# Graph layer on 100,000 nodes: Pool's scatters and gathers of the edge part issued by turns instead of four and four

## The chip, the cores and the metric

One core of a Trainium2 chip. The metric is the device time in microseconds (us), lower is better. The core has five engines, each with its own instruction stream: TensorE (PE), VectorE (DVE), ScalarE (ACT), Pool (GpSimd) and SP, which only issues DMAs here. Engines wait for each other on semaphores, and DMAs raise a semaphore by 16 when they have landed.

## What is computed

The inputs are x (100,000 nodes of 256 numbers, float32), 25,000 edges (src, dst) with src sorted by dst in the list as given, and the two 256x256 layers w1, b1 and w2, b2 of one MLP.

```
mlp(h) = relu(h @ w1 + b1) @ w2 + b2
msgs   = mlp(x[dst])                        # one message for each edge
agg    = segment_sum(msgs, src, 100000)     # summed at the edge's source node
out    = layernorm(x + mlp(x + agg))        # over the 256 numbers, eps 1e-5
```

## The kernel before

The work has two parts. The **node part** runs over 196 groups of 512 nodes. For each it computes mlp(x), stores the result in DRAM as `messages` (a message depends on the node dst alone), and writes layernorm(x + mlp(x)) to `out`, which is right for every node that is no edge's source. Beside it the edges are sorted by src, and their indices are laid out as columns of 128: `read_idx` (the source node), `dst_idx` (whose message) and `out_idx` (the row of `out`; an edge that isn't the last of its source gets an index beyond the table, and its row is dropped by the bounds check).

The **edge part** runs over 49 groups (EG) of 512 sorted edges, each in four tiles of 128 (J = 4). For group t, Pool gathers four tiles of `messages` by `dst_idx` into a buffer `md` (eight of them, four in the space of `xtt`; L337 to L342). TensorE transposes them (L431), VectorE forms the running sum over edges of one source with a scan (L750) and adds it to the transposed x of the source (L763). Then come the two layers on TensorE (L425, L443) with splits into high and low parts on ScalarE and VectorE, the add of x into `ys` on VectorE (L730, four buffers, NY = 4), the row statistics (L674, L678), the scale (L683, L685), the normalization on ScalarE (L510), and at last four scatters of the tiles of `ys` by Pool into `out` (L327).

The order on each engine is written out by hand, as a pipeline by loop index. In VectorE's and ScalarE's loop i the add of ys is that of group i - 2 and the normalization that of group i - 3; TensorE transposes the messages of group i + 2 in its loop i. In Pool's loop (L317) turn i scatters group m = i - 9 (BEHIND = 9) and then gathers group i. So turns 0 to 8 only gather, turns 9 to 48 scatter four tiles and gather four, and turns 49 to 57 only scatter. Behind each indirect DMA Pool sets one column of `spacer` with a memset (`between`, L308 to L311).

Pool's waits in a turn are two: for the normalization of group m, ahead of the first scatter (`e_norm`, L324), and for the transposes of group i - 8, which set its `md` buffer free, ahead of the first gather (`e_turned`, L335). Who waits for Pool's DMAs: VectorE's add of ys of group m + 4, for all four scatters of group m, as it writes the same buffer (`e_stored`):

```
dve.wait_ge(e_stored[n], 16 * J * (m // NY))
dve.tensor_tensor(ys[:, n, :, :], out_ps[:], xs[:, slot_of(m), :, :], ALU.add).then_inc(e_y, 1)
```

TensorE's transposes wait for the four gathers of their group (L428). SP's `load_edge(i)` (L211), which brings x of the sources of group i (`xs`, L222) and the row of equal-source flags, waits for the gathers of group i - 3 (L215) and for the add of ys of group i - 8 (L220).

Of the kernel before, what the change touches and what calls it, by code (L numbers as in the profile page):

```python
# [12 lines left out]
J = 4  # L13
# [3 lines left out]
def gnn_kernel(nc, x, xt, src, dst, w1, w2, b1, b2, out):  # L17
    N, D = x.shape
# [3 lines left out]
    EG = ET // J  # L22
# [18 lines left out]
    with ExitStack() as ctx:  # L41
        def sb(name, shape, dt=F32):
            return ctx.enter_context(nc.sbuf_tensor(name, shape, dt))

        def sem(name):
            return ctx.enter_context(nc.semaphore(name))
# [8 lines left out]
        NT, NX, NY, NV, NM, ND, NB = 6, 8, 4, 3, 4, 8, 3  # L55
# [23 lines left out]
        edge_idx, read_idx, out_idx = (sb(n, [P, ET], I32) for n in ("edge_idx", "read_idx", "out_idx"))  # L79
# [7 lines left out]
        ys = sb("ys", [P, NY, J, D])  # L87
# [30 lines left out]
        def tiles_by(g):  # L118

            return max(0, min(ET, -(-(g - STAGE) * ET // (NG - STAGE))))  # L120
# [5 lines left out]
        def md_of(i):  # L126

            n = i % ND
            return (md, n) if n < 4 else (more_md, n - 4)
# [30 lines left out]
        e_stored = [sem(f"e_stored{n}") for n in range(NY)]  # L160
# [19 lines left out]
        def by_scalar(m):  # L180

            return J if m >= NG - 2 else 2

        def uses(n, slot, slots):

            return len(range(slot, n, slots))
# [76 lines left out]
        @block.gpsimd  # L263
        def _(pool):
            pool.memset(prev_col[:], -1.0)
            pool.memset(next_col[:], -1.0)
            pool.memset(src_q[:], 0).then_inc(s_pads, 1)
            pool.memset(keys[:], FILL)
            pool.iota(number[:], pattern=[[1, QE]], base=0, channel_multiplier=QE)
            pool.iota(lane[:], pattern=[[0, 1]], base=0, channel_multiplier=1)  # L270
            pool.memset(onesf[:], 1.0)
            pool.memset(eps[:], EPS)
            pool.memset(b2zero[:], 0.0)
            pool.memset(ident[:], 0.0).then_inc(s_const, 1)
            pool.wait_ge(s_const, 1)
            pool.affine_select(out=ident[:], in_=ident[:], compare_op=ALU.not_equal, fill=1.0, base=0,
                               pattern=[[-1, P]], channel_multiplier=1).then_inc(s_const, 1)

            def find_dst(t):
                pool.indirect_dma_start(dst_idx[:, t:t + 1], None, dst,  # L280
                                        bass.IndirectOffsetOnAxis(ap=edge_idx[:, t:t + 1], axis=0)).then_inc(p_dst, 16)

            def fetch_source(t):
                i, j = t // J, t % J
                if i >= NB and j == 0:
                    pool.wait_ge(p_stored[i % NB], 16 * (i // NB))
                pool.indirect_dma_start(xg[:, i % NB, j, :], None, x,  # L287
                                        bass.IndirectOffsetOnAxis(ap=read_idx[:, t:t + 1], axis=0)).then_inc(
                                            p_x[i % NB], 16)

            for g in range(NG + 3):
                if g == STAGE + 1:
                    pool.wait_ge(s_indices, 1)
                for t in range(tiles_by(g - 1), tiles_by(g)):
                    fetch_source(t)
                m = g - 3
                if 0 <= m < NG - 2:
                    pool.wait_ge(n_shift, m + 1)
                    for j in range(by_scalar(m), J):
                        last = pool.tensor_scalar(ys[:, m % NY, j, :], ys[:, m % NY, j, :], rstd[:, m % 3, j:j + 1],  # L300
                                                  shift[:, m % 3, j:j + 1], ALU.mult, ALU.add)
                    last.then_inc(n_norm_p, 1)
                for t in range(tiles_by(g - 1), tiles_by(g)):
                    find_dst(t)

            written = [0]

            def between():  # L308

                written[0] += 1  # L310
                pool.memset(spacer[:, written[0] - 1:written[0]], 0.0)  # L311

            pool.wait_ge(p_dst, 16 * ET)
            pool.wait_ge(s_indices, 2)
            for n in range(NV):
                pool.wait_ge(n_sent[n], 16 * uses(NG, n, NV))
            for i in range(EG + BEHIND):  # L317
                m = i - BEHIND
                if m >= 0:
                    if m == 0:  # L320
                        for n in range(NY):
                            pool.wait_ge(n_stored[n], 16 * uses(NG, n, NY))
                    n = m % NY
                    pool.wait_ge(e_norm, m + 1)  # L324
                    for j in range(J):
                        t = m * J + j
                        pool.indirect_dma_start(  # L327
                            out, bass.IndirectOffsetOnAxis(ap=out_idx[:, t:t + 1], axis=0),
                            ys[:, n, j, :], None, bounds_check=N - 1, oob_is_err=False).then_inc(e_stored[n], 16)
                        between()  # L330
                if i < EG:
                    n = i % ND
                    into, at = md_of(i)
                    if i >= ND:
                        pool.wait_ge(e_turned, i - ND + 1)  # L335
                    elif i == 4:
                        pool.wait_ge(n_low, NG)  # L337
                    for j in range(J):
                        t = i * J + j
                        pool.indirect_dma_start(  # L340
                            into[:, at, j, :], None, messages,
                            bass.IndirectOffsetOnAxis(ap=dst_idx[:, t:t + 1], axis=0)).then_inc(e_md[n], 16)  # L342
                        between()
            for n in range(NY):
                pool.wait_ge(e_stored[n], 16 * J * uses(EG, n, NY))
# [463 lines left out]
```

## Time and profile before

| what | us |
|---|---|
| time, median of 3 runs | 1778.61 |
| the 3 runs | 1778.61, 1777.96, 1783.06 |
| time of the profiled execution | 1778.15 |
| its span | 1776.4 |
| TensorE (PE) busy | 1628.3 |
| VectorE (DVE) busy | 1573.1 |
| ScalarE (ACT) busy | 1337.5 |
| Pool busy | 1195.6 |

The span runs from the first to the last instruction of the profiled execution; 1.75 us of its time lie around the span. Busy times count an engine's instructions, not its waits and not the issue between them. The edge part takes the last quarter of the span: the first gather starts at 1255.46 us, the first scatter at 1306.48 and the last at 1764.63 us from the span's start. In the views, a row of the order of time gives start, duration, engine, line and operation with what it writes and reads, and in brackets the idle time of the engine ahead of it with what ended it ("issue": nothing that the profile shows). A DMA_INDIRECT row of Pool is the time that Pool takes to issue it; its data land later.

### The profile page before, as it was taken

The numbers are of one execution on the slowest core, as the hardware profiler recorded it, in microseconds if no ns is written. First come the engines' busy times: TensorE is split into PE (matmuls) and PEld (weight loads), VectorE is DVE, ScalarE is ACT, GpSimd is POOL, SyncE is SP. The second block draws the span as 40 slices with busy tenths as digits, with TensorE's granted clock in tenths as the row PEclk, the third lists the DMA queues.
The fourth block names the chain that finished last, engine by engine and source line by source line (L and its number), as shares of the span: only waits on it lengthen the run. The fifth ranks groups of instructions, "written<-read, shape, count | busy, mean of one in ns | idle before, by whom it ended". The sixth has DMA issues, their size and how long they took to land.

```text
span 1776.4 us, 32184 instructions
## 1 busy us (share of the span) xinstructions
PE 1628.3 (92%) x10618; PEld 1464.5 (82%) x10618; DVE 1573.1 (89%) x3634; ACT 1337.5 (75%) x2015; POOL 1195.6 (67%) x1579
## 2 busy tenths in 40 slices
PE   6999999999999999999999999999598888888883
PEld 5888888888999999999999989998488787777773
DVE  8999999988888888888888888888599988888893
ACT  5887888888888888888888888888356655555553
POOL 1332322377777777777777777777678888888886
PEclk9999999999999999999999999999799999999997
DMA  7999899999999999999999999998755555555531
GB/s 278 314 310 315 304 322 318 314 364 394 401 406 403 405 406 401 402 406 399 404 405 402 402 399 403 399 404 319 266 173 185 176 180 174 169 176 178 169 114 69
DMA packets 169534, 551.84 MB, mean 311 GB/s; under 512 B 31002, under 2 KB 31338, under 8 KB 169368
## 3 DMA queue, kind: packets, MB, share of 16 engines
q1 hardware_dynamic: 134872, 475.46, 71.0%
q0 software_dynamic: 34496, 74.32, 13.1%
q8 instruction: 85, 1.39, 0.3%
q14 instruction: 81, 0.66, 0.1%
HBM read 295.93 MB, written 256.64 MB: 311 GB/s over the span
## 4 chain that ended last, share of the span: by engine, by line
PE 53%; DVE 19%; POOL 14%; issue 9%; DMA 3%; ACT 1%; POOLq 0%; SPq 0%; DVEq 0%
PE out_ps L360 25%; PE hid_ps L351 24%; POOL out_dram L327 6%; PE out_ps L358 4%; DVE stats L674 4%; DVE ys L702 3%; POOL xtt L340 3%; POOL md L340 3%; DMA out_dram<-ys 2%; DVE keys L533 2%; POOL spacer L311 1%; DVE xtt L750 1%; DVE xtl L736 1%; DVE hl L756 1%; DVE mv L678 1%
## 5 line engine op out<-in xcount | busy, mean ns | idle before, releaser
L300 POOL TENSOR_SCALAR ys<-ys,rstd,shift 128x256 f32<-128x256 f32 x388 | 388.8, 1008 | 381.2 <-DVE shift L685 381.1
L360 PE MATMUL out_ps<-w2l,hh 128*128 128x256 f32 x1960 | 555.8, 284 | 0.0
L360 PE MATMUL out_ps<-w2h,hl 128*128 128x256 f32 x1960 | 555.0, 283 | 0.0
L360 PE MATMUL out_ps<-w2h,hh 128*128 128x256 f32 x1960 | 554.0, 283 | 0.0
L351 PE MATMUL hid_ps<-xth,w1h 128*128 128x512 f32 x980 | 389.6, 398 | 18.6 <-DVE xtl L593 15.7
L351 PE MATMUL hid_ps<-xth,w1l 128*128 128x512 f32 x980 | 389.8, 398 | 0.0
L351 PE MATMUL hid_ps<-xtl,w1h 128*128 128x512 f32 x980 | 389.4, 397 | 0.0
L360 PEld LDWEIGHTS out_ps<-w2h,hh 128*128 128x128 f32 x1960 | 374.4, 191 | 3.7
L360 PEld LDWEIGHTS out_ps<-w2h,hl 128*128 128x128 f32 x1960 | 374.5, 191 | 0.0
L360 PEld LDWEIGHTS out_ps<-w2l,hh 128*128 128x128 f32 x1960 | 373.6, 191 | 0.0
L674 DVE BATCH_NORM_STATS2 stats<-ys 128x6 f32<-128x256 f32 x980 | 342.5, 412 | 0.5
L465 ACT ACTIVATE hid_ps<-hid_ps,b1c 128x512 f32<-128x512 f32 x392 | 259.3, 662 | 96.2 <-PE hid_ps L351 96.1
L702 DVE TENSOR_TENSOR ys<-out_ps,xs 128x1024 f32<-128x1024 f32 x196 | 239.5, 1222 | 94.5 <-ACT ms L461 81.3
L358 PE MATMUL out_ps<-b2parts,ones 128*128 128x256 f32 x980 | 284.4, 290 | 12.9 <-DVE ys L702 6.0
L593 DVE TENSOR_TENSOR xtl<-xtt,xth 128x1024 fp32r<-128x1024 f32 x196 | 240.3, 1226 | 0.3 <-PE hid_ps L351 0.3
L461 ACT COPY ms<-out_ps 128x1024 f32<-128x1024 f32 x196 | 198.7, 1014 | 54.7 <-PE out_ps L360 53.7
L694 DVE TENSOR_TENSOR hl<-hid_ps,hh 128x1024 fp32r<-128x1024 f32 x196 | 235.1, 1199 | 3.0 <-DVE turned L533 1.5
L351 PEld LDWEIGHTS hid_ps<-xth,w1h 128*128 128x128 f32 x980 | 185.5, 189 | 53.4 <-issue 17.2
L287 POOL DMA_INDIRECT xg<-in_x_dram,read_idx x196 | 185.6, 947 | 59.6 <-issue 59.6
L327 POOL DMA_INDIRECT out_dram<-ys,out_idx x196 | 195.2, 996 | 45.0 <-issue 34.8
L358 PEld LDWEIGHTS out_ps<-b2parts,ones 128*128 128x128 f32 x980 | 188.1, 192 | 41.4 <-issue 31.9
L351 PEld LDWEIGHTS hid_ps<-xtl,w1h 128*128 128x128 f32 x980 | 185.0, 189 | 43.4
(94 smaller groups left out, 2392.9 us busy)
## 6 DMA issues: line engine op xcount, KB each, us to landing
xtt<-in_xt_dram SPq DMA_DIRECT2D x196, 512.0 KB, 10.1
messages<-ms SPq DMA_DIRECT2D x196, 512.0 KB, 8.1
xs<-in_x_dram SPq DMA_DIRECT2D x195, 512.0 KB, 7.0
out_dram<-ys SPq DMA_DIRECT2D x195, 512.0 KB, 8.7
sources<-xg SPq DMA_DIRECT2D x49, 512.0 KB, 9.3
xs<-sources SPq DMA_DIRECT2D x49, 512.0 KB, 3.6
same<-same_row SPq DMA_DIRECT2D x49, 256.0 KB, 4.0
xg<-in_x_dram,read_idx POOLq DMA_INDIRECT x196, 6.3
```

The source lines that it names most:

```text
L287: pool.indirect_dma_start(xg[:, i % NB, j, :], None, x, bass.IndirectOffsetOnAxis(ap=read_idx[:, t:t + 1], axis=0)).then_inc(p_x[i % NB], 16)
L300: last = pool.tensor_scalar(ys[:, m % NY, j, :], ys[:, m % NY, j, :], rstd[:, m % 3, j:j + 1], shift[:, m % 3, j:j + 1], ALU.mult, ALU.add)
L327: pool.indirect_dma_start(out, bass.IndirectOffsetOnAxis(ap=out_idx[:, t:t + 1], axis=0), ys[:, n, j, :], None, bounds_check=N - 1, oob_is ...
L351: done = nc.tensor.matmul(to[:, m, :], w[:, k, m * P:(m + 1) * P], v[:, n, k, :], start=(at == 0), stop=(at == len(parts) - 1))
L358: nc.tensor.matmul(out_ps[:, j, :], ones[:], b2parts[:], start=True, stop=False)
L360: done = nc.tensor.matmul(out_ps[:, j, :], v[:, n, k, j * P:(j + 1) * P], w[:, k, :], start=False, stop=(at == len(parts) - 1))
L461: nc.scalar.copy(ms[:, m % NV, :, :], out_ps[:]).then_inc(n_msg, 1)
L465: nc.scalar.activation(node_hid_ps[g % 2][:, m, :], node_hid_ps[g % 2][:, m, :], ACT.Relu, bias=b1c[:, m:m + 1]).then_inc(n_relu, 1)
L593: dve.tensor_tensor(xtl[:, j % 2, :, :], xtt[:, j % NT, :, :], xth[:, j % 3, :, :].bitcast(F32), ALU.subtract).then_inc(n_low, 1)
L674: last = dve.bn_stats(stats[:, m % 2, j, :], ys[:, m % NY, j, :])
L694: dve.tensor_tensor(hl[:, k % 2, :, :], node_hid_ps[k % 2][:], hh[:, k % 2, :, :].bitcast(F32), ALU.subtract).then_inc(n_hl, 1)
L702: dve.tensor_tensor(ys[:, m % NY, :, :], out_ps[:], xs[:, m % NX, :, :], ALU.add).then_inc(n_y, 1)
```

## The change

In each turn of Pool's loop the two runs of four become one loop over j: scatter j of group m, then gather j of group i. Both waits stand ahead of this loop, that for the normalization first. Turns that only gather or only scatter issue the same as before. Data, indices, buffers, semaphores and their counts, and the memset behind each DMA stay; a column of `spacer` now belongs to another DMA, and nothing reads it.

```diff
@@ -320,14 +320,7 @@
                     if m == 0:
                         for n in range(NY):
                             pool.wait_ge(n_stored[n], 16 * uses(NG, n, NY))
-                    n = m % NY
                     pool.wait_ge(e_norm, m + 1)
-                    for j in range(J):
-                        t = m * J + j
-                        pool.indirect_dma_start(
-                            out, bass.IndirectOffsetOnAxis(ap=out_idx[:, t:t + 1], axis=0),
-                            ys[:, n, j, :], None, bounds_check=N - 1, oob_is_err=False).then_inc(e_stored[n], 16)
-                        between()
                 if i < EG:
                     n = i % ND
                     into, at = md_of(i)
@@ -335,7 +328,14 @@
                         pool.wait_ge(e_turned, i - ND + 1)
                     elif i == 4:
                         pool.wait_ge(n_low, NG)
-                    for j in range(J):
+                for j in range(J):
+                    if m >= 0:
+                        t = m * J + j
+                        pool.indirect_dma_start(
+                            out, bass.IndirectOffsetOnAxis(ap=out_idx[:, t:t + 1], axis=0),
+                            ys[:, m % NY, j, :], None, bounds_check=N - 1, oob_is_err=False).then_inc(e_stored[m % NY], 16)
+                        between()
+                    if i < EG:
                         t = i * J + j
                         pool.indirect_dma_start(
                             into[:, at, j, :], None, messages,
```

## Rows read from the trace of the kernel before

**Rows 1.** Windows: busy us and count of PE, PEld, DVE, ACT, POOL; clock, DMA share, GB/s.
```profile
1500.00:1550.00 50.00, 40.49 (x265) 37.13 (x266) 42.99 (x79) 25.57 (x43) 42.57 (x79) 0.93 0.56 175
```
**Rows 2.** The chain of waits from 1330 to 1780 us, shares by line.
```profile
by line: POOL out_dram L327 25.2%; issue 14.2%; POOL xtt L340 11.8%; POOL md L340 10.2%; POOL spacer L311 5.7%; DVE stats L674 3.5%; DVE xtt L750 3.2%; DVE xtl L736 3.2%; DVE hl L756 3.0%; DMA out_dram<-ys,out_idx 2.8%; DVE ys L730 2.8%; DV
```
**Rows 3.** Pool in order of time, one turn (m = 38, i = 47).
```profile
1697.18 1.02 POOL L327 DMA_INDIRECT out_dram<-ys,out_idx  x1 [0.19 <-issue]
...
1698.50 1.00 POOL L327 DMA_INDIRECT out_dram<-ys,out_idx  x1 [0.18 <-issue]
...
1699.81 0.98 POOL L327 DMA_INDIRECT out_dram<-ys,out_idx  x1 [0.19 <-issue]
...
1701.10 0.98 POOL L327 DMA_INDIRECT out_dram<-ys,out_idx  x1 [0.19 <-issue]
...
1702.38 0.99 POOL L340 DMA_INDIRECT xtt<-messages,dst_idx  x1 [0.19 <-issue]
...
1703.68 0.97 POOL L340 DMA_INDIRECT xtt<-messages,dst_idx  x1 [0.19 <-issue]
...
1704.95 0.95 POOL L340 DMA_INDIRECT xtt<-messages,dst_idx  x1 [0.19 <-issue]
...
1706.20 0.95 POOL L340 DMA_INDIRECT xtt<-messages,dst_idx  x1 [0.19 <-issue]
```
**Rows 4.** Pool in order of time: first scatter, first and fourth of m = 39, first of m = 40.
```profile
1306.48 1.03 POOL L327 DMA_INDIRECT out_dram<-ys,out_idx  x1 [6.21 <-ACT ys L510]
...
1707.45 1.02 POOL L327 DMA_INDIRECT out_dram<-ys,out_idx  x1 [0.19 <-issue]
...
1711.38 0.98 POOL L327 DMA_INDIRECT out_dram<-ys,out_idx  x1 [0.19 <-issue]
...
1717.73 1.02 POOL L327 DMA_INDIRECT out_dram<-ys,out_idx  x1 [0.19 <-issue]
```
**Rows 5.** VectorE in order of time: ys adds of groups 4, 41, 42, 43, 44.
```profile
1327.10 1.21 DVE L730 TENSOR_TENSOR ys<-out_ps,xs 128x1024 f32<-128x1024 f32 x1
...
1694.55 1.23 DVE L730 TENSOR_TENSOR ys<-out_ps,xs 128x1024 f32<-128x1024 f32 x1 [0.69 <-DMA out_dram<-ys,out_idx]
...
1703.61 1.22 DVE L730 TENSOR_TENSOR ys<-out_ps,xs 128x1024 f32<-128x1024 f32 x1
...
1713.90 1.22 DVE L730 TENSOR_TENSOR ys<-out_ps,xs 128x1024 f32<-128x1024 f32 x1 [1.29 <-DMA out_dram<-ys,out_idx]
...
1724.11 1.22 DVE L730 TENSOR_TENSOR ys<-out_ps,xs 128x1024 f32<-128x1024 f32 x1 [1.21 <-DMA out_dram<-ys,out_idx]
```
**Rows 6.** Who waited for whom, 1390 to 1740 us: total, times, longest us.
```profile
DVE ys L730 <- DMA out_dram<-ys,out_idx: 36.9, 30, 2.7
```
**Rows 7.** Pool in order of time: first, last of 36 gathers; first, last of 12 scatters.
```profile
1255.46 0.94 POOL L340 DMA_INDIRECT md<-messages,dst_idx  x1 [7.79 <-DMA messages<-ms]
...
1299.21 0.95 POOL L340 DMA_INDIRECT md<-messages,dst_idx  x1 [0.19 <-issue]
...
1722.94 0.99 POOL L327 DMA_INDIRECT out_dram<-ys,out_idx  x1 [0.19 <-issue]
...
1737.12 0.98 POOL L327 DMA_INDIRECT out_dram<-ys,out_idx  x1 [0.19 <-issue]
```
**Rows 8.** Pool in order of time, node part: two gathers right behind a tensor_scalar.
```profile
911.16 0.98 POOL L280 DMA_INDIRECT dst_idx<-in_dst_dram,edge_idx  x1 [0.16 <-issue]
912.45 0.94 POOL L280 DMA_INDIRECT dst_idx<-in_dst_dram,edge_idx  x1 [0.31 <-issue]
```
**Rows 9.** ScalarE in order of time: normalization of group 40.
```profile
1697.22 2.08 ACT L510 ACTIVATE ys<-ys,shift,rstd 128x256 f32<-128x256 f32 x4
```
**Rows 10.** Pool in order of time: fourth scatter of m = 37, first of m = 44.
```profile
1690.82 0.99 POOL L327 DMA_INDIRECT out_dram<-ys,out_idx  x1 [0.19 <-issue]
...
1739.11 0.98 POOL L327 DMA_INDIRECT out_dram<-ys,out_idx  x1 [0.89 <-ACT ys L510]
```
**Rows 11.** DMA issues of the page: count, KB each, median us to landing.
```profile
xs<-sources SPq DMA_DIRECT2D x49, 512.0 KB, 3.6
```

## The prediction

> **What bounds the kernel now.** I began with the windows view, 50 us of the edge part [rows 1]: VectorE is busy 42.99 us, Pool 42.57, TensorE 40.49. Nothing at 85% looks like a bound, so the next view is the chain of waits of the edge part [rows 2]: scatters, gathers and spacers of Pool and their issue gaps are more than half of it. Then Pool's own order of time, one whole turn of its loop, m = 38 [rows 3]: eight indirect DMAs, each with 0.18 or 0.19 us idle ahead of it that is put down to issue alone, with a short spacer between them. Pool waits for nobody; the missing 15% is issue between its instructions. From the first scatter at 1306.48 (the 6.21 us idle before it are Pool's last real wait ahead of the tail) to the first scatter of m = 40 at 1717.73 [rows 4] lie 40 such turns: (1717.73 - 1306.48) / 40 = 10.281 us each.
>
> VectorE's loop could go faster: between ys adds that wait for nothing lie 1703.61 - 1694.55 = 9.06 us [rows 5]. It is held to Pool's pace by the four ys buffers: the add of group m + 4 waits until the scatters of group m have landed, 36.9 us in 30 waits [rows 6]. So **Pool's issue rate sets the edge part**, and what counts is what the new order does to the time of one turn, and to what happens after the last turn.
>
> **What the order of the DMAs costs today.** The same turn holds the number on which the case rests. Start to start, the four scatters take 1.32, 1.31, 1.29 and 1.28 us, the four gathers 1.30, 1.27, 1.25 and 1.25 [rows 3, 4]. Pure runs show the floor: 36 gathers in a row, 1255.46 to 1299.21, 43.75 / 35 = 1.250 us; 12 scatters in a row, 1722.94 to 1737.12, 14.18 / 11 = 1.289 us [rows 7]. So the first DMA after a change of kind costs 0.031 (scatter) or 0.050 us (gather) above its floor, the second 0.02, the third nothing. One turn: 4 x (1.289 + 1.250) = 10.156, and 0.125 for two changes of kind, together 10.281. This price isn't traffic: the first scatter of all, after 6.21 us idle, took 1.03 us [rows 4], as dear as any, with the last gather long issued. Nor is it the wait at the head of a turn: later first scatters of a group, which have that wait too, run at the floor [rows 7]. It looks like a state of Pool that goes with the kind of work: after a tensor_scalar the next DMA takes 0.98 us and the one behind it 0.94 [rows 8].
>
> **The change, part by part.**
> 1. *Removed or added work:* none. Scatters, gathers, spacers, their data and semaphores are as many as before: 0.
> 2. *Changes of kind:* from two in a turn to eight. No row shows strict alternation, so it is bounded. Below: if Pool keeps both kinds at hand, every DMA is at its floor, 10.156, or -0.125 us a turn. Above: if no DMA gets a neighbour of its kind and each pays both the first's and the second's price, a pair costs 1.341 + 1.320 = 2.661, a turn 10.64, or +0.363. I take the nearest row: every DMA follows one of the other kind, as the first of a run does, so it costs what that costs: 1.32 + 1.30 = 2.62 a pair, 10.48 a turn, **+0.199 us**. 39 turns lie ahead of the point that sets the tail (S0 of m = 39): 39 x 0.199 = **+7.8 us**.
> 3. *The last scatter moves back.* S3 is the fourth DMA of a turn now, 1711.38 - 1707.45 = 3.93 us after S0 [rows 4]; it becomes the seventh, 3 x 2.62 = 7.86 us. All through the loop that is hidden: the normalization of group 40 starts at 1697.22 and takes 2.08 us, ended 1699.30 [rows 9], and its scatter starts at 1717.73, 18.4 us later; the compute loop slides back by 3.9 us against Pool and leaves 14.5. Early on there is more room: the add of group 4, the first that needs a scatter, starts at 1327.10 [rows 5], and S3 of group 0 would begin at 1306.48 + 7.86 = 1314.34.
> 4. *The tail.* After the last gather only scatters are left, Pool becomes quicker than compute, and at S0 of group 44 waits for its normalization (0.89 us idle [rows 10]); here the cover of part 3 is gone. Today: S0(39) 1707.45, its S3 landed and the add of group 43 at 1713.90 (2.52 us after S3 began), the next add at 1724.11, held by S3(40) [rows 5]: S0(39) + 16.66. Then: 7.86 + 2.52 + one free VectorE loop of 9.06 = 19.44 after S0(39). Difference **+2.8 us**, carried through VectorE's loop and the normalizations to the last scatter. If a landing is as late as S3(37)'s (1690.82 to 1694.55, 3.73 us [rows 5, 10]), 1.2 us more.
> 5. *Waits merged:* the first scatter now also stands behind the gather's wait for transposes of group i - 8. Those run four compute loops ahead of the normalization for which the scatter waits anyway: 0. Gathers now stand behind the scatters' wait only as they did. The last gather stays last in the turn, so SP's queue, where the loads of sources wait for gathers, sees it only by the longer turn; the loads that wait there for a ys add slide by 3.9 us, take 3.6 us to land [rows 11], and are read four compute loops later: 0.
>
> Sum: +7.8 + 2.8 = **+10.6 us**. The profiled execution's span is 1776.4, its time 1778.15 us, 1.75 around it; that makes 1788.7. The median shown is 1778.61, 0.46 above; from there it is **1789 us**, +0.6%. A difference under 0.3%, 5.3 us, can't be told from no change.
>
> **The rivals.**
> A. *Half the price.* If the excess belongs half to the last DMA and half to the one before it, alternation pays what the second of a run pays: 1.31 + 1.27 = 2.58 a pair, 10.32 a turn, 39 x 0.039 = +1.5, tail +2.7: 1782.8, no change that can be told, or just over. For it: the second of each run does cost 0.02. Against: after a tensor_scalar the second is at its floor at once [rows 8].
> B. *Both prices on each* (the upper bound): 39 x 0.363 = +14.2, tail +2.9: 1795.7. For it: recovery takes two DMAs, which alternation never gives.
> C. *Not slower: both kinds stay at hand.* Place: each DMA of the turn; price: 39 x -0.125 = -4.9, tail +2.5: 1776.3, no change. It decides from a pair of 2.55 us down, where what the turns gain, 39 x (10.281 - 10.2), pays for the tail. Against: a turn is only eight DMAs long, the same two kinds come round 40 times, and they're still cold at each change.
> D. *Scatter and gather overlap inside Pool.* If one half of a scatter's issue ran beside the other half of a gather's, each DMA could come as far under its floor as a change now puts it over: 1.258 + 1.200 = 2.458 a pair, -0.449 x 39 = -17.5, tail +2.3: 1763.4. Against: at each change of kind this overlap would exist today, and there the interval rises, to 1.32 and 1.30 [rows 3]. The Trainium skill, GPSIMD Engine Reference, section When to use GPSIMD, has a rule that speaks for it: a DMA of Pool is made by a pair of its cores, one writing the read descriptors and one the write descriptors. By that rule two kinds with opposite halves would fit into each other; the trace doesn't bear it out at a single change.
> That the change doesn't do what it says is no case: Pool issues in the order of the program, with nothing that plans it anew.
>
> **How the numbers follow.** The forecast gets 0.46: nearest row, and the state that it needs comes twice in each of the 40 turns. A 0.20, B 0.14, C 0.13, D 0.07. Slower: 0.46 + 0.14 and 0.05 of A, where a late landing lifts it over 5.3 us = 0.65. Same: the rest of A and C = 0.28. Faster: D = 0.07. The range runs from just under C to just over B, 1775.5 to 1797, and leaves out D and the outer edge of B; the forecast's own, with both landings, is 1786 to 1792.
>
> **What would show it.** Pool's order of time after the change: scatter at 1.02, gather at 0.99 us by turns, pairs of 2.62, turns of 10.48, no idle but issue. Pairs of 2.54 are C, 2.58 A, 2.66 B, less than 2.54 D. S3 7.9 us behind S0; the ys adds still wait for landings in nearly every loop; no wait of Pool for a normalization before the tail, and there some 3 us at S0 of group 44. A Pool that waits for normalizations within the loop, or ys adds that wait for nothing, would make the whole argument wrong.

## The result, and the profile after

The changed kernel takes 1789.6 us (median of 10 runs, 1785.38 to 1790.92) against 1778.95 us of the kernel before (median of 10 runs). The two medians lie 10.65 us apart; the ratio of the two sets of runs is 1.0054, 95% interval [1.0043, 1.0064], which is slower by 9.6 us, 7.6 to 11.4. The profiled execution took 1790.74 us with a span of 1789.0.

First the windows view of the changed kernel, the stretch of [rows 1], with the same columns:

```profile
1500.00:1550.00 50.00, 43.18 (x280) 39.19 (x280) 42.53 (x80) 26.39 (x44) 42.67 (x79) 0.93 0.55 174
```

Pool is busy as long as before (42.67 us for 42.57) and the clock is the same, so this view doesn't show what the turns lost. Pool in order of time does, one turn (m = 18) and the first scatter of the next; it answers to [rows 3]:

```profile
1497.72 1.02 POOL L334 DMA_INDIRECT out_dram<-ys,out_idx  x1 [0.19 <-issue]
...
1499.05 0.97 POOL L340 DMA_INDIRECT md<-messages,dst_idx  x1 [0.19 <-issue]
...
1500.33 1.02 POOL L334 DMA_INDIRECT out_dram<-ys,out_idx  x1 [0.19 <-issue]
...
1501.65 0.98 POOL L340 DMA_INDIRECT md<-messages,dst_idx  x1 [0.18 <-issue]
...
1502.93 1.02 POOL L334 DMA_INDIRECT out_dram<-ys,out_idx  x1 [0.19 <-issue]
...
1504.25 0.98 POOL L340 DMA_INDIRECT md<-messages,dst_idx  x1 [0.18 <-issue]
...
1505.54 1.02 POOL L334 DMA_INDIRECT out_dram<-ys,out_idx  x1 [0.19 <-issue]
...
1506.86 0.98 POOL L340 DMA_INDIRECT md<-messages,dst_idx  x1 [0.18 <-issue]
...
1508.14 1.02 POOL L334 DMA_INDIRECT out_dram<-ys,out_idx  x1 [0.19 <-issue]
```

Every scatter now takes 1.02 us, as only the first of four did, and every gather 0.97 or 0.98, where the last two of four took 0.95. Start to start that is 1.32 or 1.33 and 1.28 or 1.29 us, and the turn takes 1508.14 - 1497.72 = 10.42. The idle time ahead of each is still issue alone. VectorE still waits for Pool, as before [rows 6]; who waited for whom, 1390 to 1750 us:

```profile
DVE ys L730 <- DMA out_dram<-ys,out_idx: 45.5, 33, 2.4
```

Then the frame of the edge part, from the same view: first scatter, first and last scatter of group 39, first of groups 40, 44 and 47, the last of all [rows 4, 10]:

```profile
1310.09 1.03 POOL L334 DMA_INDIRECT out_dram<-ys,out_idx  x1 [7.16 <-issue]
...
1716.57 1.02 POOL L334 DMA_INDIRECT out_dram<-ys,out_idx  x1 [0.19 <-issue]
...
1724.39 1.02 POOL L334 DMA_INDIRECT out_dram<-ys,out_idx  x1 [0.19 <-issue]
...
1726.99 1.02 POOL L334 DMA_INDIRECT out_dram<-ys,out_idx  x1 [0.19 <-issue]
...
1751.01 0.98 POOL L334 DMA_INDIRECT out_dram<-ys,out_idx  x1 [3.51 <-ACT ys L510]
...
1768.20 0.98 POOL L334 DMA_INDIRECT out_dram<-ys,out_idx  x1 [0.87 <-ACT ys L510]
...
1777.23 0.98 POOL L334 DMA_INDIRECT out_dram<-ys,out_idx  x1 [0.19 <-issue]
```

The 7.16 us ahead of the first scatter stand where Pool waited 6.21 us for a normalization before; here the view names no releaser. 40 turns take 1726.99 - 1310.09 = 416.90 us, 10.4225 each: +0.141 us a turn, 5.65 in all. From the first scatter of group 40 to the last of all it is 50.24 us; before it was 1764.63 - 1717.73 = 46.90, so +3.34. The rest of the difference between the two profiled spans, 12.6 us, lies ahead of the first scatter: 1310.09 against 1306.48, +3.61, in a part that the change doesn't touch. In the seven experiments below the first scatter starts between 1306.14 and 1308.98 us, so that part drifts by some us from run to run; why it was latest here isn't shown. The edge part itself lost 5.65 + 3.34 = 9.0 us, inside the interval of the timed runs.

The ys adds of VectorE in the tail, groups 43, 44, 45 and 48 [rows 5]:

```profile
1727.05 1.22 DVE L730 TENSOR_TENSOR ys<-out_ps,xs 128x1024 f32<-128x1024 f32 x1 [1.53 <-DMA out_dram<-ys,out_idx]
...
1735.96 1.21 DVE L730 TENSOR_TENSOR ys<-out_ps,xs 128x1024 f32<-128x1024 f32 x1
...
1744.91 1.21 DVE L730 TENSOR_TENSOR ys<-out_ps,xs 128x1024 f32<-128x1024 f32 x1
...
1763.79 1.23 DVE L730 TENSOR_TENSOR ys<-out_ps,xs 128x1024 f32<-128x1024 f32 x1 [3.25 <-PE out_ps L360]
```

The add of group 43 still waits for a landing, that of 44 no longer does: it is held by VectorE's own loop, 8.91 us, as the prediction had it (with 9.06). It lies 1735.96 - 1726.99 = 8.97 us behind the first scatter of group 40, before 6.38: +2.6. The other 0.7 us came at the very end, from somewhere else. The windows view of the stretch between the last two adds (columns as in [rows 1]; the eighth is the granted clock), first the changed kernel, then the kernel before:

```profile
1757.30:1763.80 6.50, 5.08 (x28) 4.89 (x28) 3.18 (x14) 2.56 (x6) 5.55 (x11) 0.74 0.21 73
```

```profile
1745.40:1750.40 5.00, 3.54 (x28) 3.36 (x28) 3.22 (x14) 2.57 (x6) 4.29 (x8) 1.00 0.20 71
```

The same 28 matmuls took TensorE 5.08 us instead of 3.54, as its clock was granted at 0.74 on the mean of the stretch, part of it at the lower of the two levels, 1.2 GHz. The last add comes 1.5 us later, and Pool waits 0.87 us at group 47, where it had waited for nothing; of the 1.5 us, 0.7 reach the last scatter. The same fall, a last step of 6.41 to 6.45 us between adds in place of 4.91 or 4.92, stands in six of the nine profiles (changed, twos, last scatter behind, rows dropped, gather bounds, eights) and not in three (before, last turn apart, ten ahead). With one profile of each, that these 0.7 us belong to the change isn't shown.

### The profile page after: what moved, and what is told of

The parts are those of the page before. It is cut to its first block, busy times and chain, and to the rows that moved or that the text cites. A ratio compares the mean times of both kernels' runs of the same rounds, so it can differ in the third digit from the quotient of the medians.

```text
span 1789.0 us, 32224 instructions
## 1 busy us (share of the span) xinstructions
PE 1635.2 (91%) x10618; PEld 1469.4 (82%) x10618; DVE 1573.1 (88%) x3634; ACT 1340.3 (75%) x2015; POOL 1203.6 (67%) x1579
## 2 busy tenths in 40 slices
DMA packets 169534, 551.84 MB, mean 308 GB/s; under 512 B 31002, under 2 KB 31338, under 8 KB 169368
## 4 chain that ended last, share of the span: by engine, by line
PE 48%; POOL 20%; DVE 15%; issue 9%; DMA 6%; ACT 1%; SPq 0%; POOLq 0%; DVEq 0%
PE out_ps L360 23%; PE hid_ps L351 21%; POOL out_dram L334 9%; DMA out_dram<-ys 5%; POOL xtt L340 4%; POOL md L340 4%; PE out_ps L358 4%; DVE ys L702 4%; DVE stats L674 4%; POOL spacer L311 2%; DVE keys L533 2%; DVE mv L678 1%; DVE xtt L750 1%; DVE turned L533 1%; DVE hl L694 1%
```

## The experiments

Each experiment changes only Pool's loop. In the diffs `scatter(m, j)` and `gather(i, j)` issue one DMA and its spacer as in the kernel before, and `before_scatters(m)` and `before_gathers(i)` hold the waits that stand there (`e_norm`; `e_turned`). "Turn" is the time from the first scatter of all to that of group 40, over 40; "tail" the time from there to the last scatter.

| kernel | first scatter, us | turn, us | tail, us | ratio to before, 95% |
|---|---|---|---|---|
| before | 1306.48 | 10.281 | 46.90 | 1 |
| changed | 1310.09 | 10.423 | 50.24 | 1.0054 [1.0043, 1.0064] |
| twos | 1306.74 | 10.400 | 48.78 | 1.0030 [1.0019, 1.0041] |
| last scatter behind | 1306.58 | 10.283 | 51.97 | 1.0019 [1.0010, 1.0028] |
| last turn apart | 1308.52 | 10.413 | 48.68 | 1.0029 [1.0018, 1.0039] |
| rows dropped | 1308.98 | 10.416 | 50.75 | one run, 1789.58 us |
| gather bounds | 1306.99 | 10.589 | 50.03 | one run, 1794.08 us |

**Twos.** Four changes of kind in a turn.

```diff
-                for j in range(J):
-                    if m >= 0:
-                        scatter(m, j)
-                    if i < EG:
-                        gather(i, j)
+                for h in (0, 2):
+                    if m >= 0:
+                        scatter(m, h)
+                        scatter(m, h + 1)
+                    if i < EG:
+                        gather(i, h)
+                        gather(i, h + 1)
```

> Each turn issues two scatters, two gathers, two scatters, two gathers: four changes of kind, between the two of the kernel before and the eight of the changed kernel. Theory (Pool pays for the kind of the DMAs ahead): per run of two, 0.03 + 0.02 us for scatters and 0.03 to 0.05 + 0.02 for gathers, so a turn of 10.36 to 10.40 us (before 10.28, changed 10.42); the fourth scatter begins 6.5 us after the first, which moves the tail by +1.3; in all +4 to +6 us on the kernel before. Rival, one price for each change and nothing for the second DMA: 10.28 to 10.32 us a turn, +1.5 to +3 us. Rival, traffic of both kinds in flight together: as in the changed kernel, 10.42 us a turn, +7 us.

Measured: 10.400 us a turn, at the upper end of the first theory, and +5.3 us (3.4 to 7.3). Pool in order of time, two runs:

```profile
1514.73 1.02 POOL L319 DMA_INDIRECT out_dram<-ys,out_idx  x1 [0.19 <-issue]
...
1516.06 1.00 POOL L319 DMA_INDIRECT out_dram<-ys,out_idx  x1 [0.18 <-issue]
...
1517.36 0.98 POOL L327 DMA_INDIRECT xtt<-messages,dst_idx  x1 [0.19 <-issue]
...
1518.65 0.97 POOL L327 DMA_INDIRECT xtt<-messages,dst_idx  x1 [0.19 <-issue]
...
1519.93 1.02 POOL L319 DMA_INDIRECT out_dram<-ys,out_idx  x1 [0.19 <-issue]
```

The first and the second of each run take what the first and the second of a run of four take, 1.33 and 1.30, 1.29 and 1.28. One price per change, nothing for the second, is refuted: 10.400 is far from 10.32. The rival of traffic, with 10.42, isn't ruled out by this turn; the rows dropped below decide on it. With this run the intervals of all orders can be set side by side: start-to-start means (number of cases), taken from the starts in Pool's order of time, by the place of a DMA in its run.

| place in its run | scatter | gather |
|---|---|---|
| third or later (before) | 1.289 (111) | 1.251 (111) |
| second (before) | 1.307 (41) | 1.274 (40) |
| second (twos) | 1.307 (81) | 1.273 (80) |
| first, behind four or more of the other kind (before) | 1.328 (41) | 1.293 (40) |
| first, behind two of the other kind (twos) | 1.328 (80) | 1.292 (80) |
| first, behind one of the other kind (changed) | 1.324 (160) | 1.281 (159) |

So a run of two or more costs 0.057 us above the floor for scatters and 0.065 for gathers, however long it is, and a run of one 0.035 and 0.030. A turn pays 0.12 us with fours, 0.24 with twos and 0.26 with ones: the step from twos to strict turns costs hardly anything, as there are twice as many changes at about half the price.

**Last scatter behind.** The late last scatter alone, with no more changes of kind.

```diff
                 if m >= 0:
                     before_scatters(m)
-                    for j in range(J):
+                    for j in range(J - 1):
                         scatter(m, j)
                 if i < EG:
                     before_gathers(i)
                     for j in range(J):
                         gather(i, j)
+                if m >= 0:
+                    scatter(m, J - 1)
```

> Order of the kernel before, but the fourth scatter of a group goes behind the four gathers, next to the first scatters of the following group: still two changes of kind in a turn, and the fourth scatter 5 us later. Theory (a late last scatter is hidden in the loop and costs only in the tail): turns of 10.28 us, the ys adds slide back by 5 us against Pool, Pool waits for no normalization within the loop, and the last scatter of all comes 3.9 us later after the first scatter of group 40 than before (46.9 us): +3.9 us, up to +4.6 if TensorE's clock falls in the last group as it did in the changed kernel. Rival (the late landing itself slows the loop and was part of what the turns lost): turns of 10.33 us or more, +6 us or more.

Measured: 10.283 us a turn, unchanged, and +3.4 us (1.8 to 5.0). Pool's order of time around group 40:

```profile
1716.58 1.02 POOL L319 DMA_INDIRECT out_dram<-ys,out_idx  x1 [0.19 <-issue]
...
1717.91 1.00 POOL L319 DMA_INDIRECT out_dram<-ys,out_idx  x1 [0.19 <-issue]
```

The first of these is the last scatter of group 39, dear as the first behind four gathers, the second the first scatter of group 40. The add of group 44 starts at 1728.05, 10.14 us behind the latter, 3.8 later than before; 3.9 was expected. The full tail grew by 5.07, more than the 4.6 expected at most, and the clock fell at two places: two steps between adds of the tail, 1728.05 to 1737.59 and 1750.02 to 1756.45, are 9.54 and 6.43 us where they were 8.90 and 4.92 before. The granted clock was 0.81 in the step ahead of the first of them (1719.13 to 1728.05) and 0.73 in the second. The loop hides a scatter that is 5 us late; the tail doesn't.

**Last turn apart.** The changed kernel, but its last turn with both kinds is issued four and four.

```diff
+                if i == EG - 1:
+                    for j in range(J):
+                        scatter(m, j)
+                    for j in range(J):
+                        gather(i, j)
+                    continue
                 for j in range(J):
                     if m >= 0:
                         scatter(m, j)
                     if i < EG:
                         gather(i, j)
```

> The changed kernel, but the last turn that has both kinds (scatters of group 39, gathers of group 48) issues four and four. Theory: 39 turns stay at 10.42 us, and the whole tail term goes, as the fourth scatter of group 39 is early again: from the first scatter of group 40 to the last of all 46.9 us as before, +5.5 us on the kernel before, some 3 us less than the changed kernel. Rival (the tail is lost to something else, the late compute loop or the clock): the tail stays at 50 us and the time that of the changed kernel.

Measured: a tail of 48.68 us, neither the 46.9 of the theory nor the 50 of the rival; +5.0 us in time (3.2 to 6.9). VectorE's adds of groups 42 to 44:

```profile
1714.71 1.22 DVE L747 TENSOR_TENSOR ys<-out_ps,xs 128x1024 f32<-128x1024 f32 x1 [1.44 <-DMA out_dram<-ys,out_idx]
...
1723.62 1.21 DVE L747 TENSOR_TENSOR ys<-out_ps,xs 128x1024 f32<-128x1024 f32 x1
...
1733.15 1.21 DVE L747 TENSOR_TENSOR ys<-out_ps,xs 128x1024 f32<-128x1024 f32 x1
```

The expectation was wrong, and these rows say how. The scatters of group 39 are early again, and the add of group 43 no longer waits for them; but it comes a loop, 8.91 us, behind the add of group 42, which was still held by a late landing. The compute loop had slid back by some 4 us against Pool over the whole part (the add of group 43 starts 10.48 us behind the first scatter of group 39 in the changed kernel, 6.45 before), and one turn of four and four lets it gain only some 1.4 us (10.28 against 8.91). The next step takes 9.53 us, with TensorE busy all the time at a clock of 1.00, after a step (1714.71 to 1723.62) with a granted clock of 0.81; the step behind the free one is 8.95 us in the changed kernel. So the tail term is a backlog of compute, which is the cause that the rival named, and not the lateness of one scatter: making that one early repaid 1.6 of 3.3 us. That the time came near the 5.5 us expected is luck, as the profiled edge part lost 7.05.

**Rows dropped.** The changed kernel with `bounds_check=1` on the scatters: nearly all rows of the edge part are not written.

```diff
-                            ys[:, m % NY, j, :], None, bounds_check=N - 1, ...
+                            ys[:, m % NY, j, :], None, bounds_check=1, ...
```

> The changed kernel with the scatters' bounds check at 1, so that nearly every row of the scatters is dropped and almost nothing is written to out by them: the normalized rows of the edge part are left out of the output. Theory (the price is Pool's own, by kind): in the alternating turns a scatter stays 0.03 us above the floor that the scatters of this kernel's own tail show, and a gather at 1.28 us against 1.25 in the first 36. Rival (traffic of scatters beside gathers slows the issue): both fall to their floors, a pair of the turn equals the sum of the two floors.

Measured: 10.416 us a turn, as in the changed kernel, with 22.7 MB less moved (529.15 for 551.84). Pool's order of time, by turns and then in the tail:

```profile
1514.72 1.02 POOL L334 DMA_INDIRECT out_dram<-ys,out_idx  x1 [0.19 <-issue]
...
1516.05 0.97 POOL L340 DMA_INDIRECT xtt<-messages,dst_idx  x1 [0.18 <-issue]
...
1517.33 1.02 POOL L334 DMA_INDIRECT out_dram<-ys,out_idx  x1 [0.19 <-issue]
...
1728.26 0.98 POOL L334 DMA_INDIRECT out_dram<-ys,out_idx  x1 [0.19 <-issue]
...
1739.86 0.98 POOL L334 DMA_INDIRECT out_dram<-ys,out_idx  x1 [0.19 <-issue]
```

Ten scatters lie from 1728.26 to 1739.86, 1.289 us from start to start: the same floor, and by turns the same 1.33 and 1.28 above the floors. The data that the scatters write have no part in the price; that rival falls.

**Gather bounds.** The changed kernel with a bounds check on the gathers too, which drops nothing.

```diff
                             into[:, at, j, :], None, messages,
-                            bass.IndirectOffsetOnAxis(ap=dst_idx[:, t:t + 1], axis=0)).then_inc(e_md[n], 16)
+                            bass.IndirectOffsetOnAxis(ap=dst_idx[:, t:t + 1], axis=0),
+                            bounds_check=NG * ROWS - 1, oob_is_err=False).then_inc(e_md[n], 16)
```

> The changed kernel with a bounds check on the gathers too, set so that no row is dropped; so both kinds of DMA now have the check, and differ in direction alone. Theory (the price goes with the direction): an alternating scatter stays at 1.32 us, and an alternating gather 0.03 us above the floor that the first 36 gathers of this run show, whatever the check adds to that floor (between 0 and the 0.04 us by which a scatter's floor is above a gather's). Rival (the price is that of the bounds check coming and going): a pair falls to the sum of both floors, some 2.54 to 2.58 us with no excess.

Pool's order of time, the first and last of the 36 gathers ahead of the first scatter, then a pair in the loop:

```profile
1255.08 1.02 POOL L340 DMA_INDIRECT md<-messages,dst_idx  x1 [7.80 <-DMA messages<-ms]
...
1300.70 1.00 POOL L340 DMA_INDIRECT md<-messages,dst_idx  x1 [0.19 <-issue]
...
1512.16 1.02 POOL L340 DMA_INDIRECT xtt<-messages,dst_idx  x1 [0.19 <-issue]
...
1513.48 1.02 POOL L334 DMA_INDIRECT out_dram<-ys,out_idx  x1 [0.19 <-issue]
...
1514.80 1.02 POOL L340 DMA_INDIRECT xtt<-messages,dst_idx  x1 [0.19 <-issue]
```

Measured: 10.589 us a turn. The check adds 0.05 us to the floor of a gather, more than the 0.04 expected at most: 45.62 / 35 = 1.303. A pair by turns takes 10.589 / 4 = 2.647 us, 0.055 above the floors (1.303 + 1.289); in the changed kernel it was 10.4225 / 4 - 2.539 = 0.067. By kind, the scatter starts the next DMA after 1.321 us, 0.03 above its floor as expected, the gather after 1.327, 0.02 above. Most of the price stays when both kinds have the check, so it goes mainly with the direction. A gather from another table, by another index tile, brings none: in the kernel before, the gather of a source row that starts at 913.70, right behind [rows 8], takes 0.95 us.

**Eights, and ten ahead.** Two kernels that go the other way. The first issues the scatters of two groups and then the gathers of two, with ten groups of gathers ahead of the first scatter; the second is the kernel before with `BEHIND = 10` alone.

```diff
+            AHEAD = BEHIND + 1
+            for i in range(AHEAD):
+                gathers(i)
+            for m in range(3):
+                scatters(m)
+                gathers(m + AHEAD)
+            for m in range(3, EG - AHEAD, 2):
+                scatters(m)
+                scatters(m + 1)
+                gathers(m + AHEAD)
+                gathers(m + 1 + AHEAD)
+            for m in range(EG - AHEAD, EG):
+                scatters(m)
```

> Ten groups of gathers ahead of the first scatter in place of nine, and from group 3 on the scatters of two groups and then the gathers of two groups, so one change of kind each way in two turns. Theory: a turn of 10.22 us on the mean of groups 3 to 38 (before 10.28), 2.3 us less in the loop, and the gathers that stand behind the scatters of group 39 in the kernel before are issued ahead of them, so the add of group 44 comes 1.3 us earlier after the first scatter of group 39: -3.6 us in all, -2.9 if TensorE's clock falls in the last group as in the changed kernel. Rival (the first DMA of a kind costs more, the more DMAs of the other kind went before): the first of a run of eight is dearer than the 1.33 and 1.29 us of a run of four, the turns stay at 10.25 us or more, and the gain is under 2.5 us.

> The kernel before with ten groups of gathers ahead of the first scatter: one turn with both kinds less (39), its gathers fall into Pool's idle time before the first scatter (6.2 us before, then some 1.2), the order within a turn stays. Theory: turns of 10.28 us, group 39's scatters come at the same time as before but with no gathers behind them, the add of group 44 waits for VectorE's loop instead of for the landing: -1.3 us, too little to tell in the time, to be seen in the profile. Rival (Pool's total work sets the end): the 5.1 us of that turn are gained in full.

Measured: eights 1775.03 us, ratio 0.9974 [0.9964, 0.9985], faster than both kernels: -4.7 us (2.7 to 6.4). Ten ahead 1778.19, ratio 0.9992 [0.9983, 1.0001]: no difference that can be told, so the 5.1 us of its rival are refuted. In its profile 39 turns take 400.72 us, 10.275 each, and the add of group 44 comes 15.34 us behind the first scatter of group 39, 1.3 earlier than before (16.66), as expected. Pool's order of time of the eights, end of one run of gathers, the first scatters behind it, and the first gathers of the next run:

```profile
1521.36 0.95 POOL L327 DMA_INDIRECT xtt<-messages,dst_idx  x1 [0.19 <-issue]
...
1522.61 1.01 POOL L319 DMA_INDIRECT out_dram<-ys,out_idx  x1 [0.19 <-issue]
...
1523.93 1.01 POOL L319 DMA_INDIRECT out_dram<-ys,out_idx  x1 [0.18 <-issue]
...
1525.24 0.98 POOL L319 DMA_INDIRECT out_dram<-ys,out_idx  x1 [0.19 <-issue]
...
1532.98 0.99 POOL L327 DMA_INDIRECT xtt<-messages,dst_idx  x1 [0.19 <-issue]
...
1534.27 0.96 POOL L327 DMA_INDIRECT xtt<-messages,dst_idx  x1 [0.19 <-issue]
```

The first behind eight takes 1.32 and 1.29 us, no more than behind two: what is lost in a change doesn't grow. The 39 turns take 1706.50 - 1307.88 = 398.62 us, 2.35 less than 39 of the kernel before, and the add of group 44 comes 1721.86 - 1706.50 = 15.36 us behind the first scatter of group 39, where it was 16.66: both as expected. In the profiled execution 1.4 of these 3.65 us were given back in the tail, 455.88 from first to last scatter against 458.15, where TensorE's clock fell again (0.81 in the stretch from 1713 to 1722, with 9.59 us for the step behind it, and 0.74 in the last group). So the profiled edge part gained 2.3 us and the timed runs 4.7; the difference isn't explained.

## Why the prediction was right, and where a term was off

**The bound.** Shown: Pool waits for nothing in the loop in all of these kernels, and the time of a turn follows the order of its DMAs, or what one of them costs (gather bounds). The second wait ahead of the first scatter cost nothing, as forecast: the interval in which both waits lie, from the last gather of a turn to the next first scatter, is 1.281 us on the mean, those of the other three gathers 1.281 and 1.282.

**The price of a change of kind.** The forecast took every DMA by turns for the first of a run, and read 1.32 and 1.30 from one turn; the means of such first DMAs are 1.328 and 1.293, with nearly the same sum. That comes close for scatters: 1.324 us. It was too dear for gathers: 1.281, as the first gather behind one scatter is cheaper than behind several. So this term of the sum was mis-sized: 39 x 0.199 = 7.8 us forecast, 39 x 0.141 = 5.5 measured. A pair measured 2.606: the forecast's 2.62 is off by 0.014, rival A (2.58) by 0.026, B (2.66) and C (2.54) by more than 0.05. D (2.458) is refuted for this kernel, in which a memset stands between any two DMAs: no mean interval of the table lies under the floors. The Trainium skill, GPSIMD Engine Reference, section When to use GPSIMD, says that two cores of Pool share the making of a DMA, one for the read descriptors and one for the write descriptors; the trace shows no overlap between a scatter and the gather behind it that would come of that.

**The loop hides the late scatter.** Shown by moving it alone: 10.283 us a turn. In the changed kernel the normalization of group 40 ends at 1710.81 and its scatter starts at 1726.99, 16.2 us of room where 14.5 were forecast. No wait of Pool for a normalization came before the tail; the first was the 3.51 us at group 44, where some 3 were forecast.

**The tail.** The forecast counted it from the first scatter of group 39: +2.8 us. From there the add of group 44 came after 1735.96 - 1716.57 = 19.39 us, forecast 19.44, before 16.66: +2.7. To the last scatter it is 60.66 us, before 57.18: +3.5, with 0.7 from TensorE's clock in the last group, which wasn't in the sum. The mechanism needs one more word than the prediction gave it: it is the backlog of compute over several turns that costs, and making one turn early again repays only part of it.

**The total.** The two terms add up to 5.5 + 3.5 = 9.0 us in the profile against 10.6 forecast, and the timed runs say 9.6 (7.6 to 11.4). That the median came within a microsecond of the forecast is partly luck: the turn term was 2.3 too large, the tail 0.7 too small, and the part ahead of the first scatter drifts by more than either.

What stays open: what in Pool is lost at a change of direction. It is not the data that the scatters write, no wait, no change of table, and mostly not the bounds check; it is recovered by the third DMA of a kind and doesn't grow from two DMAs of the other kind to eight. That it is a state of Pool, as the prediction had it, is argued from this and not shown.

## What to carry to other kernels

An engine that issues all the time is a bound even at 85% busy, and then the order of its own instructions has a price: compare the intervals of a kind right behind a change with those inside a long run, multiply, and group like with like as far as buffers and waits allow. A completion that becomes later may cost nothing for 40 turns and still be paid in full where the pipeline drains, so work the last turns out by themselves. When a total comes out right, check the terms one by one: here two errors and a drift nearly cancelled.

## What the hardware showed that was not expected

The first gather behind a single scatter is cheaper than behind several (1.281 us behind one, 1.292 behind two, 1.293 behind four). A bounds check that drops nothing adds 0.05 us to each gather's issue, and scatters whose rows are nearly all dropped issue no faster (1.289 us) than those that write. TensorE's granted clock fell in single stretches of the tail, at other places in different kernels: 0.74 in the last group of the changed kernel, 1.00 there before, behind an idle of 2.65 and 2.67 us between the last two second layers. Each such fall moved an add by 0.6 or 1.5 us and the last scatter by some 0.7, so tail differences under 2 us are not to be read from one profile.
